# Routed experts: order of the weight loads and of one split on ScalarE

### Which function is being tuned?

```python
scores = softmax(xf @ gate_w)
_, sel = top_k(scores + expert_bias, 2)
...
routed_in = xf[token_idx] * top_scores_sorted[:, None]
h = silu(ragged_dot(routed_in, w1, counts)) * ragged_dot(routed_in, w3, counts)
routed_out = ragged_dot(h, w2, counts)
out = silu(xf @ sw1) * (xf @ sw3) @ sw2
out = out.at[token_idx].add(routed_out)
```

### Which lines change?

Two orders change and nothing is added or left out. On the queue of SyncE, in each group's turn, the weights of the next group are asked for ahead of the entries of the group after it. On ScalarE, the high part of the next group's second weight matrix (w3) is copied behind the first tanh and its follower, where it stood ahead of them.

```diff
--- before.py
+++ after.py
@@ -1120,10 +1120,10 @@
                             fetch_entries(group)
                             fetch_weights(group)
                             fetch_entries(back(group, -1))
+                        if left:
+                            fetch_weights(back(group, -1))
                         if left > 1:
                             fetch_entries(back(group, -2))
-                        if left:
-                            fetch_weights(back(group, -1))
                     each_group(sp, work)
 
                 @block.tensor
@@ -1249,10 +1249,10 @@
                             split_down(group)
                         if left:
                             split_up(after, 0)
-                            split_up(after, 1)
                         tanh(group, 0)
                         inner_hi(group, 0)
                         if left:
+                            split_up(after, 1)
                             scale_rows(after, 0)
                             scale_rows(after, 1)
                         tanh(group, 1)
```

### What does the profiler show before the change?

One profiled execution on the slowest core, in us unless ns is written; L12 is line 12 of the kernel. 1 busy time (PEld: TensorE's weight loads), 2 busy tenths in 40 slices (PEclk: granted clock), 3 DMA queues, 4 the chain that ended last, 5 costly groups with the idle time before them and its releaser, 6 DMA issues. The chain is left out here.

```text
span 6521.9 us, 103228 instructions
## 1 busy us (share of the span) xinstructions
PE 6009.0 (92%) x30728; PEld 4921.2 (75%) x30728; DVE 4215.8 (65%) x9884; ACT 2833.2 (43%) x5254; POOL 2085.0 (32%) x1725
## 2 busy tenths in 40 slices
PE   5999999999999999999999968888888888888888
PEld 4888888888888888888888856677767776777677
DVE  4777777777777777777777744555445544555454
ACT  3444444444444444444444423333333433343343
POOL 1333333333333333333333323333333333333332
PEclk8999999999999999999999989999999999999999
DMA  2111111111111111111111135545554455445531
GB/s 68 46 47 42 44 47 42 44 47 42 44 47 43 44 47 42 44 47 43 43 47 43 37 98 136 127 123 127 131 137 119 121 131 139 124 126 127 139 93 53
DMA packets 317084, 504.76 MB, mean 77 GB/s; under 512 B 78644, under 2 KB 151348, under 8 KB 316916
## 3 DMA queue, kind: packets, MB, share of 16 engines
q1 hardware_dynamic: 246132, 372.56, 18.6%
q0 software_dynamic: 70912, 131.71, 10.7%
HBM read 379.30 MB, written 140.28 MB: 80 GB/s over the span
## 5 line engine op out<-in xcount | busy, mean ns | idle before, releaser
L1402 POOL DMA_INDIRECT out_dram<-res,goal x280 | 569.5, 2034 | 1153.7 <-DMA out_dram<-res,goal 742.5
L1146 PE MATMUL ps<-rT_hi,up_hi 128*128 128x512 f32 x1960 | 608.0, 436 | 317.5 <-DVE egb L1329 315.9
L1146 PEld LDWEIGHTS ps<-rT_hi,up_hi 128*128 128x128 f32 x1960 | 404.3, 210 | 439.7 <-DVE egb L1329 345.3
L1319 DVE SCALAR_TENSOR_TENSOR ega<-eth,ps 128x512 f32<-128x512 f32 (+1 forms) x280 | 190.8, 681 | 793.4 <-ACT eth L1233 792.9
L1211 ACT ACTIVATE up_hi<-raw 128x1792 fp32r<-128x1792 f32 x140 | 237.7, 1699 | 993.0 <-DMA raw<-in_L_ffn_w 851.6
L619 ACT ACTIVATE e<-ps,shift 128x512 f32<-128x512 f32 x512 | 347.4, 683 | 671.4 <-DVE shift L718 635.5
L1146 PE MATMUL ps<-rT_lo,up_hi 128*128 128x512 f32 x1960 | 586.2, 424 | 0.0
L1146 PE MATMUL ps<-rT_hi,up_lo 128*128 128x512 f32 x1960 | 561.1, 409 | 0.0
L1390 POOL DMA_INDIRECT rows<-normed_rows,entries x280 | 291.7, 1042 | 706.3 <-PE ps L1137 608.1
L1146 PEld LDWEIGHTS ps<-rT_lo,up_hi 128*128 128x128 f32 x1960 | 406.5, 207 | 101.7
L1146 PEld LDWEIGHTS ps<-rT_hi,up_lo 128*128 128x128 f32 x1960 | 391.4, 200 | 96.8
(11 more groups left out here) (210 smaller groups left out, 15161.7 us busy)
## 6 DMA issues: line engine op xcount, KB each, us to landing
raw<-in_L_ffn_w SPq DMA_DIRECT2D x140, 768.0 KB, 9.7
X<-in_x SPq DMA_DIRECT2D x128, 750.0 KB
raw<-in_L_ffn_w SPq DMA_DIRECT2D x70, 896.0 KB, 5.2
normed_rows<-y SPq DMA_DIRECT2D x128, 250.0 KB
out_dram<-h SPq DMA_DIRECT2D x128, 250.0 KB
raw<-in_L_ffn_w SPq DMA_DIRECT2D x210, 128.0 KB, 8.8
rows<-normed_rows,entries POOLq DMA_INDIRECT x280
out_dram<-res,goal POOLq DMA_INDIRECT x280
```

Of the source, the lines that this page charges most:

```text
L1146: ins = nc.tensor.matmul(ps[:, bank, :], w[a][:, k, col:col + P], rT[b][:, k, :], start=(k == 0 and i == 0), stop=(k == KC - 1 and i == 2))
L1402: nc.gpsimd.indirect_dma_start(out, bass.IndirectOffsetOnAxis(ap=goal[group[1] % 2][:, i:i + 1], axis=0), res[i][:], None, bounds_check=la ...
```

### How long did it take before?

| what | before |
|---|---|
| median of 3 executions | 6518.05 us (6516.14 to 6518.54) |
| profiled execution, its own time | 6523.92 us |
| its span in the profile | 6521.9 us |
| TensorE matmul busy over the span | 6009.0 us (92%) |
| VectorE / ScalarE / GpSimd busy | 4215.8 (65%) / 2833.2 (43%) / 2085.0 us (32%) |
| 4000 to 4500 us (routed stage): matmul busy, granted clock | 440.90 us of 500, 0.92 |

### What was predicted before the run?

TensorE and one stall per group were taken to bound the routed stage. Removing 4.64 us of stall and 1.6 us of slow matmuls over 69 groups gives some 440 us, less a few: 6,080 us, range 6,040 to 6,145.

### What happened to the run time?

The kernel now needs 7.1% less time.

The kernel after takes 6055.24 us (median of 4 executions, 6053.23 to 6056.73) against 6518.3 us for the kernel before beside it: a ratio of 0.9289, 95% interval 0.9273 to 0.9305, or 463 us less.

A forecast was written before the change was run, and what follows sets the result against it.

The forecast's parts named there:

- one wait per group, for egb of the first block: Routed stage, third column block of "up": TensorE waits for egb, 4.64 us in the group shown, 315.9 us over 70 groups.
- the first tanh stands behind two splits: ScalarE takes the first tanh after both high parts of the next weights; the first waited 12.66 us for DMA.
- the second split no longer stands ahead of the tanh: On ScalarE the change moves the second weight split behind the first tanh; no separate size was given.
- a group of 37.97 us becomes about 31.6 us: Routed group: without the 4.64 us stall 33.33 us, without 1.6 us of slow matmuls about 31.6, 6.3 to 6.4 less.
- some 440 us less, 6,080 us: Whole kernel: 6.3 to 6.4 us less in each of 69 groups gives some 440 us; predicted time 6,080 us.
- the slow matmuls behind the stall: TensorE after the stall: first eight matmuls take 3.50 us against about 1.87; this 1.6 us a group goes too.
- The stall itself: TensorE's wait for egb before the third block of "up": 4.64 us a group, removed by the change.
- The few us taken back for loads beside gathers and added rows: Whole kernel: a few us taken off the gain for weight loads now running beside gathers and added rows.
- the strongest way to a slower kernel: Four added rows at 10 us each set a 40 us group, 1.5 to 2 us over; 6,640 us; slower: 0.03.

### Why was the prediction right, and where its sum was short?

Cause: the weights of the next group were asked for too late. On SyncE's in-order queue they stood behind a fetch of entries that had to wait for VectorE's copy of the goals: in one group the raw buffer was free at 5009.43 us, the goals were copied by 5029.43, and the weights were asked for at 5031.64. With the queue's order changed alone the kernel takes 6054.17 us, against 6055.24 us with both changes and 6518 to 6522 us before. The queue's order is the whole gain of the change.

- *Said: TensorE loses its time in one wait per group, for egb of the first block.* Right: 315.9 us of such waits before, none after, and TensorE's idle time over the span fell by 315.2 us.
- *Said: egb is late because the first tanh stands behind two splits, the first of which waits 12.66 us for its DMA.* Right. After, ScalarE splits without a wait ahead of the group, and its tanh waits for TensorE alone. One measurement bears out the link to the goals: with the goals copied earlier and both orders left as before, the kernel takes 6268.87 us, 253 us less, though 114.1 us of waits for egb stay.
- *Said: the second split no longer stands ahead of the tanh, given as part of the same removal.* This part is not needed: with early loads both splits end 4.16 us before the tanh can start. With the new order on ScalarE alone the kernel takes 6250.77 us: the second split is out of the chain, but the first still waits 12.70 us for its weights.
- *Said: a group of 37.97 us becomes about 31.6 us, with egb some 5 us ahead of its use.* Right for the new group: 31.59 us, and 4.7 us ahead.
- *Said: some 440 us less, 6,080 us.* It is 463 us less, 6055.24 us. The terms of the sum, 4.64 and 1.63 us, make 6.27 us a group or 433 us; 6.3 to 6.4 was rounded up. The mis-sized term is the slow matmuls behind the stall: 1.6 us, taken from one group whose first eight matmuls took 3.50 us. By TensorE's timeline this loss ran from 1.1 to 2.9 us after one stall or another, and over the kernel the busy time of the same 30,728 matmuls fell by 151.9 us, 2.2 us for each of 69 groups. The stall itself was sized well, 4.64 us against 315.2 / 69 = 4.57 us. Together that is 6.8 us a group by the profiled spans. The few us taken back for loads beside gathers and added rows were not lost: in the routed stage TensorE is then busy 500.00 of 500 us.
- *Said: the strongest way to a slower kernel is added rows of 10 us each in a chain.* It did not come. One of them beside a weight load lasts 9.81 us (9.58 before), the next 5.90 us, and the one that opens the next round waits for VectorE's copy of TensorE's result. Over the kernel GpSimd's waits of one added row for the last fell from 742.5 to 688.4 us.

The trace before shows the loss by the clock: 1.00 granted up to the end of a 4.64 us stall, 0.52 in the 3.50 us behind it, and 1.00 again. The Trainium skill, in "TensorE: Matmul & The Clock Gate", section "HAM oscillation — how this bites in real kernels", says that a wait for a DMA ahead of each batch of matmuls can get TensorE's clock throttled, so that each batch starts at the low one. The trace before agrees, though its wait is for VectorE's egb: the matmuls of "up", which run behind the stalls, make up 145.2 us of the 151.9 us of busy time that the change gave back, out of 467.1 us between the two profiled spans.

The Trainium skill, in "DMA: Bandwidth & Descriptors", section "Rules for kernel authors", advises to issue a DMA early, compute, and wait for it late. The trace agrees here: asked for at 5012.53 us and used at 5029.70 us, the load costs ScalarE no wait, where the late one cost 12.66 us.

### What carries over to other kernels?

When a transfer comes late, look at what stands ahead of its request on the in-order queue, and not only at its own buffer: here the buffer had been free for 22 us of a group of 38 us, and the entries ahead waited for something unrelated. Where the engine that waits is the bottleneck, count the stall and the slow stretch behind it, and take the second from the busy time over many repetitions rather than from one. Of two changes that take away the same wait, try each alone: one of them may be all of the gain.

### What did the runs show of the hardware?

The clock did not fall after every gap. With ScalarE's order changed alone, gaps of 0.98 and 1.43 us in one group, and others like them in the rest, left the matmuls at full speed (1.08 us for four, granted clock 1.00 in the routed stage), while a stall of 4.78 us in the kernel before was followed by twelve or more slow ones in one group and by nine or ten in the next. With the goals copied earlier, a stall of 2.45 us was followed by slow matmuls (2.07 us for the first four, granted clock 0.56 in the 3.37 us behind it) and one of 3.21 us was not (1.21 us, granted clock 1.00), so the length of the stall alone does not tell what follows. The same load, asked for a few microseconds earlier, took 7.5 and 9.7 us to its use instead of 5.2 us: asking a little earlier put it beside two gathers and an added row (that these slowed it is not shown), and with the request 21.6 us ahead of the group (5012.53 for 5034.09) the length of its flight no longer mattered.
